# Issuing the first half's row maxima ahead of the store of the reciprocals, in a gated cross-attention and mixture-of-experts block

## The chip, the cores and the metric

The kernel runs on one core of one Trainium2 chip. The metric is the device time in microseconds (us) of one execution; lower is better. Times given as a median come from unprofiled runs, and the trace comes from one profiled execution.

## The reference

The block takes 32 sequences of 256 tokens with 256 features. Both sublayers add to the residual through a gate.

```python
def _L0_xattn_ref(query, key, value, Wq, bq, Wk, bk, Wv, bv, Wo, bo):   # 16 heads of 16
    q = _split_heads(query @ Wq + bq, B, S)
    k = _split_heads(key @ Wk + bk, B, S)
    v = _split_heads(value @ Wv + bv, B, S)
    score = jnp.einsum('bhqd,bhkd->bhqk', q, k) / np.sqrt(HEAD_DIM)
    weights = jax.nn.softmax(score, axis=-1)
    attn = jnp.einsum('bhqk,bhkd->bhqd', weights, v)
    ...
    return out @ Wo + bo

x = x + jnp.tanh(g_xattn[0]) * _L0_xattn_ref(_layernorm(x, axis=-1), ctx_1024, ctx_1024, ...)
x = x + jnp.tanh(g_ffn[0]) * _L0_ffn_ref(_layernorm(x, axis=-1), L0_ffn_router_w, L0_ffn_wg, L0_ffn_wu, L0_ffn_wd)
```

`_L0_ffn_ref` routes each token to 2 of 8 experts, keeps at most 1280 tokens for an expert, and computes `silu(g) * u` and the down projection for them. The change lies in the attention alone.

## The kernel before, in words

The program has two parts that follow each other: `attention` (about the first 830 us of the trace) and `experts`. Everything below is about `attention`.

Every engine runs the same pipelined loop over 32 sequences (`run`, L82): 37 numbered steps i with nine of them written out ahead (i = 0 to 8, and one for -1), 21 in a hardware loop of 7 trips of three (i = 9 to 29), and seven written out behind (i = 30 to 36). A sequence b passes through several steps: in step b its queries and keys are projected and split into a high and a low 16-bit part; in step b + 1 (`LAG_B`) the scores are computed with queries as rows, and VectorE takes the maximum of each row (`mx`, L825); in step b + 2 (`LAG_C`) TensorE computes the scores again with keys as rows, now with the maxima subtracted inside the product, ScalarE takes the exponential (`pT`, L695), and TensorE multiplies by the values; in step b + 3 the sums of the exponentials are turned into reciprocals; in step b + 4 they scale the result. A step does 8 pairs of heads, t = 0 to 7.

The order of work on each engine is the order in which its code is written; nothing is scheduled by a planner. Between engines there are only semaphore waits.

All transfers of the loop are issued by SyncE (SP), in one stream, in the order of `step` (L305). SP waits in place: a wait holds back every transfer written behind it. The transfers that matter here, in their order from the middle of step i to the start of step i + 1:

- `stack` (L303) copies the high and low parts of the keys into `ka`: four transfers `ka<-kh`, two `ka<-kl`.
- L386 to L391: SP waits until VectorE has computed the reciprocals (`rec`, at t = 6, L874), and stores them to DRAM, `rinv<-rec` (128 x 32 numbers, 16 KB).
- L392 to L397: SP waits until ScalarE has copied the transposed row maxima of heads t = 0 to 3 into `mrow` (`max_out`, L667, at t = 4), and `max_to_rows(rr, 0)` (L292) issues two small transfers `qa<-mrow`, which put the maxima into the last row of the operand `qa`. TensorE waits for these two (`m_stack[0]`, L544) before the first `key_scores` of step i + 1, L551.
- L398 to L405: SP waits until the store of the reciprocals has landed (`rec_out`), and reads them back, spread over the partitions, `rb<-rinv`.
- L406 to L411: `xr<-in_x`, the input of a later residual.
- In step i + 1: `xt<-in_x` and `cT<-in_ctx` (L311, L317), the inputs of later steps; and, when `x_out` says that the maxima of t = 4 to 7 are in `mrow` (L321), the other two `qa<-mrow`, `max_to_rows(rr, 1)`. These maxima are transposed by TensorE right after the first `key_scores` of step i + 1 (L583 to L585).
- Then the stacks of the queries (`qa<-qh`), the outputs, the sums `rsum<-u`, the eight transfers `uc<-u`, `qa<-ql`, `den<-rsum` (which brings the sums back for VectorE's reciprocals), and the stacks of the keys again.

The store of the reciprocals and the read of them are the two ends of one trip through DRAM, so SP's wait at L402 lasts until the store is complete.

Of the kernel before, what the change touches and what calls it, by code (L numbers as in the profile page):

```python
# [53 lines left out]
LAG_B, LAG_C, LAG_D, LAG_E = 1, 2, 4, 5  # L54
# [4 lines left out]
X_USES = (LAG_B + 1, LAG_E, LAG_B, LAG_E, -1)  # L59
P_K, P_V, P_O, P_Q = range(4)  # L60
X_MAX1, X_Z2, X_MAX0, X_ROUTE, X_Z = range(5)
# [8 lines left out]
def active(i, lag):  # L70

    return not isinstance(i, int) or 0 <= i - lag < B


def uses(i, lags, k):

    if isinstance(i, int):
        return sum(min(max(i - lag, 0), B) for lag in lags) + sum(active(i, lag) for lag in lags[:k])
    return i * len(lags) + (k - sum(lags))
# [13 lines left out]
def lagged(r, turn, lag):  # L93

    q = (r - lag) // NBUF
    return (r - lag) % NBUF, turn + q
# [12 lines left out]
def attention(nc, dram, wsel, ident, raw):  # L109
# [4 lines left out]
    with ExitStack() as es:  # L114
# [6 lines left out]
        def sem(name):  # L121
            return es.enter_context(nc.semaphore(name))
# [87 lines left out]
        x_mm, x_out = sem("x_mm"), sem("x_out")  # L210
# [66 lines left out]
        def alone(eng):  # L277

            eng.sem_inc(waited, 1)

        @block.sync
        def _(sp):
            sp.dma_start(xt[:, 0, :, :], token_rows(x, 0, D)).then_inc(x_in[0], 16)
            for dst, src in ((wq_sb, dram["wq"]), (wk_sb, dram["wk"]), (wv_sb, dram["wv"]), (wo_sb, dram["wo"]),
                             (rt_sb, dram["router"])):
                sp.dma_start(dst[:], src.rearrange("(c p) n -> p c n", p=P)).then_inc(const_in, 16)
            for dst, src in ((bq_raw, dram["bq"]), (bk_raw, dram["bk"])):
                sp.dma_start(dst[:], src).then_inc(const_in, 16)
            for dst, src in ((bv_sb, dram["bv"]), (bo_sb, dram["bo"]), (g_raw, dram["g_xattn"])):
                sp.dma_start(dst[:], src.partition_broadcast(P)).then_inc(const_in, 16)  # L290

            def max_to_rows(rr, half):  # L292

                for a in range(KC):
                    row = HROWS * a + KROWS
                    sp.dma_start(qa[rr][row:row + 1, 4 * half:4 * half + 4, :],
                                 mrow[4 * a:4 * a + 4, half, :]).then_inc(m_stack[half], 16)

            def stack(dst, n, src, done):

                for a in range(KC):
                    row = HROWS * a + HD * n
                    sp.dma_start(dst[row:row + HD, :, :], src[:, a, :]).then_inc(done, 16)  # L303

            def step(i, r, turn):  # L305
                if active(i, -2):

                    if due(i):
                        sp.wait_ge(z_done, i)
                    alone(sp)  # L310
                    sp.dma_start(xt[:, (r + 2) % NBUF, :, :], token_rows(x, i + 2, D)).then_inc(x_in[(r + 2) % NBUF], 16)  # L311
                if active(i, -1):

                    if due(i - 1):
                        sp.wait_ge(p_mm, uses(i - 1, P_USES, P_V) + 1)
                    alone(sp)
                    sp.dma_start(cT[:, (r + 1) % NBUF, :, :], token_rows(ctx_t, i + 1, S)).then_inc(c_in[(r + 1) % NBUF], 16)  # L317
                if active(i, LAG_B + 1):

                    rr, _ = lagged(r, turn, LAG_B + 1)  # L320
                    sp.wait_ge(x_out, uses(i, X_USES, X_MAX1) + 1)  # L321
                    alone(sp)
                    max_to_rows(rr, 1)
                if active(i, 0):

                    sp.wait_ge(qh_done, i + 1)
                    alone(sp)
                    if isinstance(i, int) and i < NBUF:
                        sp.wait_ge(mrow_set, KC * NBUF)
                    if due(i - 2):  # L330
                        sp.wait_ge(k_sc, PAIRS_B * (i - 2))
                    alone(sp)
                    stack(qa[r], 0, qh, q_stack)
                    stack(qa[r], 2, qh, q_stack)
                if active(i, LAG_E):
                    b = i - LAG_E
                    sp.wait_ge(x1_done, b + 1)
                    alone(sp)
                    sp.dma_start(token_rows(out, b, D), x1[:]).then_inc(x1_out, 16)
                if active(i, LAG_E + 1):  # L340

                    b = i - LAG_E - 1
                    rr, _ = lagged(r, turn, LAG_E + 1)
                    sp.wait_ge(wt_done, b + 1)
                    alone(sp)
                    sp.dma_start(token_rows(rows, b, ROW), zr[rr][:]).then_inc(rows_out, 16)
                if active(i, LAG_C + 1):

                    b = i - LAG_C - 1
                    rr, _ = lagged(r, turn, LAG_C + 1)  # L350
                    sp.wait_ge(u_done, 2 * b + 2)
                    for g in range(2):
                        sp.dma_start(rsum.rearrange("(j a c q) -> a j c q", j=4, a=2, c=KC)[g],
                                     u[HD:P:32, g:4:2, :]).then_inc(den_out, 16)
                    if due(b - 2):
                        sp.wait_ge(an_done, b - 2)
                    for g in range(2):
                        for j in range(4):
                            p0 = 32 * j + HD * g
                            sp.dma_start(uc[p0:p0 + HD, rr, :, :], u[32 * j:32 * j + HD, g:4:2, :]).then_inc(uc_in, 16)  # L360
                if active(i, 0):

                    sp.wait_ge(ql_done, i + 1)
                    alone(sp)
                    stack(qa[r], 1, ql, q_stack)
                if active(i, LAG_C + 1):

                    b = i - LAG_C - 1
                    sp.wait_ge(den_out, 32 * (b + 1))
                    if due(b):  # L370
                        sp.wait_ge(rec_done, b)
                    alone(sp)
                    sp.dma_start(den[:], rsum.rearrange("(p n) -> p n", p=P)).then_inc(den_in, 16)
                if active(i, 0):

                    sp.wait_ge(kh_done, i + 1)
                    alone(sp)
                    stack(ka[r], 0, kh, k_stack)
                    stack(ka[r], 1, kh, k_stack)
                    sp.wait_ge(kl_done, i + 1)  # L380
                    alone(sp)
                    stack(ka[r], 2, kl, k_stack)
                if active(i, LAG_C + 1):

                    b = i - LAG_C - 1
                    sp.wait_ge(rec_done, b + 1)  # L386
                    alone(sp)
                    if due(b):
                        sp.wait_ge(rb_in, 16 * b)
                    alone(sp)  # L390
                    sp.dma_start(rinv.rearrange("(p n) -> p n", p=P), rec[:]).then_inc(rec_out, 16)  # L391
                if active(i, LAG_B):  # L392

                    rr, _ = lagged(r, turn, LAG_B)
                    sp.wait_ge(x_out, uses(i, X_USES, X_MAX0) + 1)
                    alone(sp)
                    max_to_rows(rr, 0)  # L397
                if active(i, LAG_C + 1):  # L398

                    b = i - LAG_C - 1  # L400
                    rr, _ = lagged(r, turn, LAG_C + 1)
                    sp.wait_ge(rec_out, 16 * (b + 1))  # L402
                    alone(sp)
                    sp.dma_start(rb[:, rr, :, :], rinv.rearrange("(j n) -> j n", j=8).unsqueeze(1)
                                 .to_broadcast([8, HD, KC * S])).then_inc(rb_in, 16)  # L405
                if active(i, LAG_D - 1):  # L406
                    b = i - LAG_D + 1
                    if due(b):
                        sp.wait_ge(xb_done, b)
                    alone(sp)  # L410
                    sp.dma_start(xr[:], token_rows(x, b, D)).then_inc(xr_in, 16)  # L411

                if isinstance(i, int) and B <= i < B + PREP:

                    load_weights(sp, dram, raw, 0, i - B, raw_in0)

            run(sp, step)

            sp.wait_ge(wt_done, B)
            alone(sp)  # L420
            sp.dma_start(token_rows(rows, B - 1, ROW), zr[(B - 1) % NBUF][:]).then_inc(rows_out, 16)
            sp.wait_ge(raw_in0, 48)
            sp.wait_ge(x1_out, 16 * B)
            sp.wait_ge(rows_out, 16 * B)
# [1176 lines left out]
```

## Time and profile before

| what | value |
|---|---|
| median of three unprofiled runs | 1604.19 us (1598.98 to 1605.3) |
| profiled execution, its own time | 1598.62 us |
| span of the trace | 1596.8 us |
| mean granted TensorE clock | 0.924 of full speed |
| attention / experts, about | 830 us / 767 us |

The profiled execution's time exceeds its span by 1.8 us, for what lies around the span. The page's rows give, for each engine, busy time and what ended its idle time. The rows of SP list one issue each: SP's time is not counted as busy in the page, but each issue has a start and a duration, and the gap behind it is either the few instructions between two issues or a wait. What an issue's row lasts is the issue, not the transfer; the transfer's landing is a separate figure.

### The profile page before, as it was taken

What the parts mean: (1) busy time and instruction counts of PE and PEld (TensorE: products, weight loads), DVE (VectorE), ACT (ScalarE), POOL (GpSimd) and SP (SyncE); (2) the same over time, 40 slices, a digit from 0 to 9 for tenths busy, and PEclk for the clock granted to TensorE, in tenths of its full rate; (3) what the DMA queues carried; (4) which work ended last, traced back from release to release, by engine and by line L of the source; (5) the groups of instructions that cost most, each with busy time, mean ns of one, the idle gap of its engine ahead of it and who ended that gap; (6) DMA issues with size and microseconds to landing.
All of it is one profiled execution on the core that took longest, in us unless ns stands there. A gap on an engine that the chain in (4) does not pass through costs nothing. (4 is left out here: it accounts for less than half of the span.)

```text
span 1596.8 us, 34442 instructions
## 1 busy us (share of the span) xinstructions
PE 1345.4 (84%) x12245; PEld 997.3 (62%) x12245; DVE 1060.5 (66%) x2233; ACT 657.4 (41%) x1092; POOL 452.7 (28%) x451
## 2 busy tenths in 40 slices
PE   3888988988988988896731399999999999999995
PEld 2445544555545545553420188989898889898885
DVE  2767877888888878786438675747575566665432
ACT  1555555555555555554420033334343343333321
POOL 4122322322332232232110122333333333233322
PEclk9999999999999999998755599999999999999998
DMA  3233443443443333333332022332323232322121
GB/s 105 71 112 91 125 124 91 122 126 98 118 124 112 108 120 116 102 118 94 111 107 79 18 74 58 78 71 58 91 54 87 63 83 60 86 32 38 31 31 20
DMA packets 158160, 136.02 MB, mean 85 GB/s; under 512 B 28000, under 2 KB 147168, under 8 KB 158048
## 3 DMA queue, kind: packets, MB, share of 16 engines
q1 hardware_dynamic: 142688, 113.19, 24.0%
q0 software_dynamic: 15360, 21.31, 8.2%
q8 instruction: 74, 1.21, 0.3%
q14 instruction: 38, 0.31, 0.1%
HBM read 71.64 MB, written 28.97 MB: 63 GB/s over the span
## 5 line engine op out<-in xcount | busy, mean ns | idle before, releaser
L825 DVE TENSOR_REDUCE mx<-ps_s 128x4 f32<-128x1024 f32 x256 | 312.6, 1221 | 114.4 <-PE ps_s L536 111.0
L695 ACT ACTIVATE pT<-ps_k 128x1024 f32<-128x1024 f32 x256 | 261.7, 1022 | 239.3 <-PE ps_k L551 239.1
L1523 DVE SCALAR_TENSOR_TENSOR hs<-ps_u,sg 128x512 f32<-128x512 f32 x160 | 109.7, 689 | 260.5 <-ACT sg L1335 260.5
L1335 ACT ACTIVATE sg<-ps_g 128x512 f32<-128x512 f32 x160 | 95.5, 597 | 402.1 <-PE ps_u L1246 402.1
L1152 POOL DMA_INDIRECT out_rows<-y,sidx x80 | 135.4, 1693 | 419.5 <-DVE y L1509 187.3
L551 PE MATMUL ps_k<-qa,ka 49*128 49x256 f16 x1024 | 106.8, 289 | 100.9 <-DMA qa<-mrow 88.4
L1246 PE MATMUL ps_g<-zh,wh 128*128 128x256 f16 x640 | 174.9, 273 | 5.0 <-issue 2.0
L1260 PE MATMUL ps_y<-wh,hh 128*128 128x256 f16 x640 | 174.5, 273 | 2.8 <-DVE hl L1500 2.8
L1246 PE MATMUL ps_g<-zh,wl 128*128 128x256 f16 x640 | 175.0, 273 | 0.0
L1246 PE MATMUL ps_g<-zl,wh 128*128 128x256 f16 x640 | 174.9, 273 | 0.0
L1246 PE MATMUL ps_u<-zh,wh 128*128 128x256 f16 x640 | 174.6, 273 | 0.0
L1246 PE MATMUL ps_u<-zl,wh 128*128 128x256 f16 x640 | 174.5, 273 | 0.0
L1246 PE MATMUL ps_u<-zh,wl 128*128 128x256 f16 x640 | 174.5, 273 | 0.0
L1260 PE MATMUL ps_y<-wl,hh 128*128 128x256 f16 x640 | 174.4, 273 | 0.0
L1260 PE MATMUL ps_y<-wh,hl 128*128 128x256 f16 x640 | 174.4, 273 | 0.0
L565 PE MATMUL ps_v<-pT,va 128*32 128x256 f32 x2048 | 155.5, 426 | 1.1 <-ACT pT L695 1.1
L551 PEld LDWEIGHTS ps_k<-qa,ka 49*128 49x128 f16 x1024 | 29.8, 96 | 193.1 <-issue 79.6
L1136 POOL DMA_INDIRECT got<-rows,gidx x80 | 89.2, 1115 | 114.0 <-DVE sidx L1471 74.9
L493 POOL TENSOR_TENSOR ve<-mv,eps_sb 128x2 f32<-128x2 f32 x32 | 6.2, 194 | 387.5 <-DVE mv L885 387.5
L536 PE MATMUL ps_s<-ka,qa 48*128 48x256 f16 x1024 | 105.7, 286 | 7.8 <-DVE mx L825 7.6
L1500 DVE TENSOR_TENSOR hl<-hs,hh 128x512 f16<-128x512 f32 x160 | 109.5, 684 | 2.2
L1324 ACT CAST hh<-hs 128x512 f16<-128x512 f32 x160 | 98.1, 613 | 20.9 <-DVE hs L1523 20.8
(162 smaller groups left out, 2509.6 us busy)
## 6 DMA issues: line engine op xcount, KB each, us to landing
rows<-zr SPq DMA_DIRECT2D x32, 264.0 KB, 2.2
xt<-in_x SPq DMA_DIRECT2D x32, 256.0 KB, 3.9
cT<-in_ctx SPq DMA_DIRECT2D x32, 256.0 KB, 4.1
qa<-qh SPq DMA_DIRECT2D x128, 64.0 KB, 2.6
ka<-kh SPq DMA_DIRECT2D x128, 64.0 KB, 2.6
uc<-u SPq DMA_DIRECT2D x256, 32.0 KB, 2.0
rb<-rinv SPq DMA_DIRECT2D x32, 256.0 KB
xr<-in_x SPq DMA_DIRECT2D x32, 256.0 KB, 3.6
```

The lines of the kernel that those rows point to most:

```text
L536: last = nc.tensor.matmul(ps_s[:, a * 512 + c * S:a * 512 + (c + 1) * S], qa[rB][lo:lo + KROWS, t, c * P:(c + 1) * P], ka[rB][lo:lo + KROW ...
L551: last = nc.tensor.matmul(ps_k[:, a * 512 + c * S:a * 512 + (c + 1) * S], ka[rC][lo:lo + KROWS + 1, t, c * P:(c + 1) * P], qa[rC][lo:lo + ...
L565: last = nc.tensor.matmul(ps_v[g // 2][32 * j:32 * j + 32, (g % 2) * S:(g % 2 + 1) * S], va[:, rr, c, head_of(s), :], pT[:, (s // 2) % NPT ...
L695: nc.scalar.activation(pT[:, t % NPT, :, :, :].rearrange("p a c q -> p (a c q)"), ps_k[:], ACT.Exp, scale=SM_SCALE / M_SCALE).then_inc(p_d ...
L825: nc.vector.tensor_reduce(mx[:, t // 4, :, :, t % 4].rearrange("p c a -> p a c"), ps_s[:].rearrange("p (a c k) -> p a c k", a=KC, c=TC), A ...
L1152: nc.gpsimd.indirect_dma_start(out=out_rows, out_offset=bass.IndirectOffsetOnAxis(ap=sidx[ep][:, t:t + 1], axis=0), in_=y[par][:, c, :], i ...
L1246: last = nc.tensor.matmul(bank[:, h * CS:(h + 1) * CS], w[:, a:a + P], zz[:, c, :], start=(k == 0), stop=(k == len(terms) - 1))
L1260: last = nc.tensor.matmul(ps_y[par][:, c * D:(c + 1) * D], hx[:, f, c * P:(c + 1) * P], w[:, a:a + D], start=(k == 0), stop=(k == len(term ...
L1324: nc.scalar.copy(hh[par][:, 2 * m:2 * m + 2, :], hs[m % 2][:]).then_inc(hh_done, 1)
L1335: nc.scalar.activation(sg[m % 2][:], ps_g[m % 2][:].rearrange("p (c q) -> p c q", c=2), ACT.Silu, scale=1.0 / (Z_SCALE * W_SCALE)).then_in ...
L1500: nc.vector.tensor_tensor(hl[par][:, 2 * m:2 * m + 2, :], hs[m % 2][:], hh[par][:, 2 * m:2 * m + 2, :], ALU.subtract).then_inc(hl_done, 1)
L1523: nc.vector.scalar_tensor_tensor(out=hs[m % 2][:], in0=ps_u[m % 2][:].rearrange("p (c q) -> p c q", c=2), scalar=H_SCALE / (Z_SCALE * W_SC ...
```

## The change

Two blocks of SP's `step` change places. The wait for the maxima of t = 0 to 3 and the two transfers that it guards (`max_to_rows(rr, 0)`) now stand ahead of the wait for the reciprocals and their store. The wait for the store's landing and the read `rb<-rinv` follow the store directly. No instruction is added or removed, and no other engine's program changes.

```diff
@@ -380,6 +380,12 @@
                     sp.wait_ge(kl_done, i + 1)
                     alone(sp)
                     stack(ka[r], 2, kl, k_stack)
+                if active(i, LAG_B):
+
+                    rr, _ = lagged(r, turn, LAG_B)
+                    sp.wait_ge(x_out, uses(i, X_USES, X_MAX0) + 1)
+                    alone(sp)
+                    max_to_rows(rr, 0)
                 if active(i, LAG_C + 1):
 
                     b = i - LAG_C - 1
@@ -389,12 +395,6 @@
                         sp.wait_ge(rb_in, 16 * b)
                     alone(sp)
                     sp.dma_start(rinv.rearrange("(p n) -> p n", p=P), rec[:]).then_inc(rec_out, 16)
-                if active(i, LAG_B):
-
-                    rr, _ = lagged(r, turn, LAG_B)
-                    sp.wait_ge(x_out, uses(i, X_USES, X_MAX0) + 1)
-                    alone(sp)
-                    max_to_rows(rr, 0)
                 if active(i, LAG_C + 1):
 
                     b = i - LAG_C - 1
```

In SP's program before, the end of a step in the loop reads as follows (the waits that the first issue of a row carries stand in brackets; REGISTER_ALU rows compute a wait's value):

```order
218 L391 DMA rinv<-rec 128x32 [waits rb_in]
219 L395 REGISTER_ALU
220 L296 DMA qa<-mrow 1x4x256 [waits x_out]
221 L296 DMA qa<-mrow 1x4x256
222 L402 REGISTER_ALU
223 L404 DMA rb<-rinv 128x1x512 [waits rec_out]
```

The two transfers of maxima stand between the store and the read that waits for it. In SP's program now, the same place:

```order
218 L296 DMA qa<-mrow 1x4x256 [waits x_out]
219 L296 DMA qa<-mrow 1x4x256
220 L395 REGISTER_ALU [waits rec_done]
221 L397 DMA rinv<-rec 128x32 [waits rb_in]
222 L402 REGISTER_ALU
223 L404 DMA rb<-rinv 128x1x512 [waits rec_out]
```

Nothing is issued any more between the store and the read. On SP ahead of the loop, in the written-out steps, the same piece as a difference:

```order
 L303 DMA ka<-kl 16x8x256
-L391 DMA rinv<-rec 128x32 [waits rec_done,rb_in]
-L296 DMA qa<-mrow 1x4x256 [waits x_out]
-L296 DMA qa<-mrow 1x4x256
+L296 DMA qa<-mrow 1x4x256 [waits x_out]
+L296 DMA qa<-mrow 1x4x256
+L397 DMA rinv<-rec 128x32 [waits rec_done,rb_in]
 L404 DMA rb<-rinv 128x1x512 [waits rec_out]
```

The swap is in force wherever both blocks exist, in the thirty steps i = 3 to 32. In steps 33 and 34 only the store and the read exist, so nothing changes there.

## Rows read from the trace of the kernel before

**Rows 1.** The page, part 1: span, and busy time, share and instructions of TensorE.
```profile
span 1596.8 us, 34442 instructions
...
PE 1345.4 (84%) x12245; PEld 997.3 (62%) x12245; DVE 1060.5 (66%) x2233; ACT 657.4 (41%) x1092; POOL 452.7 (28%) x451
```

**Rows 2.** The page, part 5: key scores; busy, mean ns, idle before, releaser.
```profile
L551 PE MATMUL ps_k<-qa,ka 49*128 49x256 f16 x1024 | 106.8, 289 | 100.9 <-DMA qa<-mrow 88.4
```

**Rows 3.** Timeline of SP in the loop: start us, duration us, engine, line, transfer.
```profile
416.78 0.45 SPq L391 DMA_DIRECT2D rinv<-rec  x1
417.42 1.39 SPq L296 DMA_DIRECT2D qa<-mrow  x2
419.00 0.65 SPq L404 DMA_DIRECT2D rb<-rinv  x1
...
421.85 0.37 SPq L317 DMA_DIRECT2D cT<-in_ctx  x1
422.43 1.26 SPq L296 DMA_DIRECT2D qa<-mrow  x2
...
440.69 0.37 SPq L391 DMA_DIRECT2D rinv<-rec  x1
```

**Rows 4.** Waits of SP, 227 to 700 us, the only row: total, times, longest.
```profile
SPq L279 <- ACT mrow L667: 0.2, 1, 0.2
```

**Rows 5.** Timeline of SP: store of the reciprocals, first and last of the loop's 21.
```profile
227.40 0.36 SPq L391 DMA_DIRECT2D rinv<-rec  x1
...
697.75 0.45 SPq L391 DMA_DIRECT2D rinv<-rec  x1
```

**Rows 6.** Two steps: stretch, length, busy PE, PEld, DVE, ACT, POOL; clock, DMA share, GB/s.
```profile
396.80:420.00 23.20, 19.27 (x182) 11.52 (x184) 18.71 (x44) 12.75 (x22) 7.46 (x10) 0.99 0.40 116
420.00:443.70 23.70, 21.80 (x180) 12.76 (x180) 18.60 (x42) 12.88 (x22) 5.70 (x6) 0.87 0.39 113
```

**Rows 7.** Timelines of TensorE and ScalarE behind the maxima of rows 3; idle in brackets.
```profile
419.96 0.61 PE L551 MATMUL ps_k<-qa,ka 49*128 49x256 f16 x4 [3.46 <-DMA qa<-mrow]
...
421.63 0.37 ACT L667 ACTIVATE mrow<-ps_x 8x256 f16<-8x256 f32 x1
```

**Rows 8.** Timeline of SP in step 4, one of the written-out steps ahead of the loop.
```profile
109.10 0.45 SPq L391 DMA_DIRECT2D rinv<-rec  x1
109.66 1.36 SPq L296 DMA_DIRECT2D qa<-mrow  x2
111.14 0.63 SPq L404 DMA_DIRECT2D rb<-rinv  x1
...
112.91 0.40 SPq L317 DMA_DIRECT2D cT<-in_ctx  x1
113.93 1.24 SPq L296 DMA_DIRECT2D qa<-mrow  x2
```

**Rows 9.** Timeline of SP, step 33, where no maxima are issued between store and read.
```profile
788.66 0.34 SPq L391 DMA_DIRECT2D rinv<-rec  x1
790.14 0.67 SPq L404 DMA_DIRECT2D rb<-rinv  x1
```

**Rows 10.** Transfers that write `rinv`: from the start of the issue to the landing.
```profile
DMA to landing us min/median/max: 1.4/1.8/2.1
```

**Rows 11.** The page, part 6: stack of the keys' low parts; KB, median us to landing.
```profile
ka<-kl SPq DMA_DIRECT2D x64, 64.0 KB, 2.5
```

**Rows 12.** Timelines at the end of step 32: ScalarE, SP and TensorE.
```profile
763.20 0.36 ACT L667 ACTIVATE mrow<-ps_x 8x256 f16<-8x256 f32 x1
...
769.05 1.02 ACT L695 ACTIVATE pT<-ps_k 128x1024 f32<-128x1024 f32 x1
...
770.04 0.34 SPq L391 DMA_DIRECT2D rinv<-rec  x1
770.49 1.36 SPq L296 DMA_DIRECT2D qa<-mrow  x2
...
772.93 0.61 PE L551 MATMUL ps_k<-qa,ka 49*128 49x256 f16 x4 [3.53 <-DMA qa<-mrow]
```

**Rows 13.** Timeline of VectorE in the slower of these steps: the reciprocals.
```profile
439.52 0.34 DVE L874 RECIPROCAL rec<-den 128x32 f32<-128x32 f32 x1
```

## The prediction

> **What bounds the kernel now.** I read the page's busy times first. TensorE is busy for 84% of the span [rows 1], and the costliest groups of instructions name one large stall on it: the first key scores of a step were idle 100.9 us in all, 88.4 us of them until the transfers `qa<-mrow` landed [rows 2]. Read alone, this row says that TensorE is the bound and that earlier maxima would pay. So the next question is why these maxima are late, and that is read on their issuer. The timeline of SP through one step of the loop shows issue after issue: a store of 0.45 us, a gap of 0.19 us, two transfers in 1.39 us, a gap of 0.19 us, the read, and so on to the next store, 23.91 us later [rows 3]. Are these gaps waits? The view of SP's waits from 227 to 700 us has a single row, 0.2 us in total [rows 4], while 20 steps passed there in 697.75 - 227.40 = 470.35 us, 23.5 us a step [rows 5]. A stream that waited 0.2 us in some 470 us is the bound: in the loop **SP's issue time sets the period**, and TensorE's stall is what is left of that period when its own work is done. A step has 34 transfers, all from SP. TensorE's busy time in a step is 19.27 us at a granted clock of 0.99 and 21.80 us at 0.87 [rows 6], either way under the period.
>
> There is a second ring, close behind: from the first maxima's issue over TensorE and ScalarE to the second maxima's issue. In the loop the issue at 417.42 lets TensorE start at 419.96, and ScalarE ends its copy of the other maxima at 421.63 + 0.37 = 422.00 [rows 7], 4.58 us after the issue. SP came to that point at 421.85 + 0.37 = 422.22 and issued at 422.43 [rows 3], so SP was the later one, by about 0.2 us. In the written-out steps ahead of the loop it is the other way: SP was through with `cT` at 113.31, but issued at 113.93, 4.27 us behind the first maxima [rows 8]. There the ring through TensorE decides.
>
> **The change, part by part.** The moved block is two issues. The count of issues stays, so SP's own work stays. Two things move.
>
> First, the maxima come earlier. In the loop their issue takes the store's place, 417.42 - 416.78 = 0.64 us earlier [rows 3]; in the written-out steps 0.56 us earlier [rows 8]. As long as SP sets the period this shortens TensorE's path only, and what it gains is idle time further on.
>
> Second, the store comes later, by the two issues and a gap, and nothing is left between it and the read that waits for its landing. In the loop, count from the store's old place. Before, the read started at 419.00 - 416.78 = 2.22 us. Of these the issue and its gap take 0.64 us, and the maxima with theirs 1.58 us: the store's landing lay beside that work. Now the maxima take 1.39 + 0.19 = 1.58 us, the store starts there, and the read follows a landing later: at 1.58 + L, with L from the start of the store's issue to the read's. The loss is 1.58 + L - 2.22 = **L - 0.64 us a step**. This is an idle wait on the engine that sets the period, so it counts in full; behind it are queued, in this order, `rb`, `xr`, `xt`, `cT`, the second maxima, and every stack.
>
> What is L? The trace has the new order already, in step 33, where no maxima exist: 790.14 - 788.66 = 1.48 us [rows 9]. That is the low end, since nothing was issued just ahead of that store. The landings of this store are 1.4 us at the least, 1.8 in the median, 2.1 at the most [rows 10]; with the 0.08 us by which step 33's read followed its landing, the high end is L = 2.2, and the median would give 1.9. The median belongs to stores issued right behind the key stacks, whose own landing takes 2.5 us [rows 11]. Now two 2 KB transfers and 1.6 us lie between them, so I stay near the quiet row and take L = 1.6.
>
> The Trainium skill, page DMA: Bandwidth & Descriptors, section Queues, rings and completion order, says that a semaphore's increment lands only after every earlier write of the same DMA engine. That would explain 1.8 against 1.4 here, by stores that wait for the stacks ahead of them, and would bring L down to 1.48 once the stacks have landed: a sum of 16 us where 1.6 gives 19.3. The same page, section Anatomy of one DMA, puts about 2.0 us of fixed cost on a transfer, most of it the write's receipt; with that the sum would be some 32 us. The quiet row's 1.48 us speaks against the second.
>
> Loop: 21 steps x (1.6 - 0.64) = **+20.2 us**.
>
> Steps 3 to 8, written out: before, the second maxima were issued 113.93 - 109.10 = 4.83 us after the store's start. Now: the first maxima 1.36, a gap of 0.11, L = 1.6, then from the read's start to the end of `cT` 113.31 - 111.14 = 2.17, and a gap of 0.11: 5.35 us. The ring through TensorE would allow 4.27 us, so here the bound passes from TensorE to SP, and 0.52 us a step is lost: 6 x 0.52 = **+3.1 us**.
>
> Steps 30 to 32 come out the other way. SP has fewer transfers there (no `xt` and `cT` are left), so in steps 30 and 31 the ring through TensorE decides and gains the 0.56 us: **-1.1 us**. In step 32 there are no stacks either, and SP sat at the wait for the reciprocals until 770.04, with the maxima, which ScalarE had ready at 763.56, queued behind it. TensorE then stood idle for 3.53 us until 772.93 [rows 12]. Now the maxima go out at once; what is late next is the last exponential of the step, which frees the scores' buffer at 769.05 + 1.02 = 770.07. The gain is 772.93 - 770.07 = **-2.9 us**.
>
> Sum: 20.2 + 3.1 - 1.1 - 2.9 = **+19.3 us**. Against the profiled execution, 1598.6 us (span 1596.8 [rows 1] and 1.8 around it), that gives 1617.9. The median of the runs before is 5.6 us higher, so the same sum gives 1623.5 there; I forecast 1623.
>
> What hides the rest: the wait for the maxima, now earlier on SP, costs nothing, since ScalarE copies them at t = 4, in step 32 at 763.56, some 7 us ahead of the reciprocals. The reciprocals' wait gets later by 1.58 us and has more room: even in the step with the lower clock they were done at 439.52 + 0.34 = 439.86, and SP's issue came at 440.69 [rows 3, 13]. `rb` and `xr` come about 1 us later in a step, but are used only in the step behind.
>
> **Rivals.**
>
> *TensorE's stall is the true bound (faster).* The page's large row [rows 2] speaks for it. Its place is the ring through the first maxima. If the read's delay were absorbed, say by a store landing before SP reaches the read, the gain would be 21 x 0.64 + 6 x 0.56 + 4.0 = 20.8 us: 1583. The point from which it decides is L under 0.64 us in the loop; no landing was under 1.4 [rows 10], and SP had no wait to give up [rows 4].
>
> *A wash.* The delay is taken up by slack in SP's stream that the waits' view leaves out, such as instruction fetch at the loop's end, which a waiting SP might do meanwhile, and the tail gains its 4 us. Then 1596 to 1612. Against it: an issue does not get shorter because the one ahead came later.
>
> *Slower than forecast: TensorE's clock.* With a longer idle stretch each step the granted clock could fall further. From 0.99 to 0.87 the busy time rose by 2.5 us [rows 6]; at 0.75 it would be about 19.1 / 0.75 = 25.5 us (an estimate), over the new period of 24.5, and TensorE would set it: another 1 us and more a step, some 20 to 30 us in all, 1645 to 1650.
>
> *The change does nothing.* This is excluded by the program: the order on SP does change in thirty steps.
>
> **How the numbers follow.** The forecast's case gets 0.79, the clock case 0.05, the wash 0.09, the gain 0.07. The forecast's own bounds: L = 1.48 gives 21 x 0.84 + 6 x 0.40 = 20.0, and the tail may gain 7 us instead of 4.0, if TensorE, idle for less, also keeps its clock there; that is +13, or 1612 against the profiled execution. L = 2.2 gives 21 x 1.56 + 6 x 1.12 = 39.5, less nothing if the tail's gain is lost later: 1638 from the profiled execution, 1644 from the median. I cut the upper end at 1638 and put the lower at 1611; that holds about 0.8. About 0.5%, 8 us, is what a measurement of this kernel can tell from no change. Slower by more than that: 0.84. Within it: 0.09. Faster: 0.07.
>
> **What would show it.** Right: in SP's waits a new row on the landing of `rinv`, some 25 to 29 times, about 1 us each; the period of the loop 24.5 us, and read minus store near 1.6 us, with 1.39 us of maxima ahead of them; TensorE's idle time before the key scores larger in the loop, although its transfers come earlier, and gone in the step behind step 32. The sum fails if the period grows by less than L - 0.64 (then SP had slack), if L is at 1.9 (then each step costs 0.3 us more, 8 us in all), or if the busy time of TensorE in a step exceeds 23 us (the clock case). The direction fails if the period shrinks.

## The result and the profile after

| kernel | median us | lowest to highest | runs |
|---|---|---|---|
| before | 1603.49 | 1598.98 to 1605.3 | 4 |
| with the change | 1621.89 | 1620.09 to 1622.06 | 4 |

The ratio is 1.0116, with a 95% interval of 1.0094 to 1.0139: the changed kernel is slower by 18.4 us (15 to 22). The forecast was 1623 us in a range of 1611 to 1638.

The page after, parts 1 and 5, answers to [rows 1, 2]:

```profile
span 1620.1 us, 34442 instructions
...
PE 1357.2 (84%) x12245; PEld 1002.6 (62%) x12245; DVE 1062.3 (66%) x2233; ACT 654.9 (40%) x1092; POOL 452.3 (28%) x451
...
L551 PE MATMUL ps_k<-qa,ka 49*128 49x256 f16 x1024 | 108.1, 292 | 114.6 <-DMA qa<-mrow 84.1
```

The large row of [rows 2] got larger, from 100.9 to 114.6 us of idle time, although each step's transfers of maxima now go out earlier relative to SP's other work. The growth is not in the wait for the maxima, whose part fell from 88.4 to 84.1 us. In 20 steps of the loop TensorE waited 57.0 us for them before and 56.1 us after, while its waits at this line for the exponentials (`pT`, L695) rose from 0.5 to 15.0 us. The size of such a row alone does not say what sets the period. The waits of TensorE at this line, 20 steps of the loop, before (227 to 700 us) and after (236 to 724 us), are:

```profile
PE ps_k L551 <- DMA qa<-mrow: 57.0, 20, 3.9
PE ps_k L551 <- ACT pT L695: 0.5, 1, 0.5
```

```profile
PE ps_k L551 <- DMA qa<-mrow: 56.1, 20, 3.2
PE ps_k L551 <- ACT pT L695: 15.0, 16, 2.1
```

SP's timeline after, one step of the loop (start us, duration us, line, transfer), answers to [rows 3]:

```profile
431.27 1.38 SPq L296 DMA_DIRECT2D qa<-mrow  x2
432.85 0.34 SPq L397 DMA_DIRECT2D rinv<-rec  x1
434.35 0.66 SPq L404 DMA_DIRECT2D rb<-rinv  x1
...
437.22 0.37 SPq L317 DMA_DIRECT2D cT<-in_ctx  x1
437.81 1.26 SPq L296 DMA_DIRECT2D qa<-mrow  x2
...
456.01 1.38 SPq L296 DMA_DIRECT2D qa<-mrow  x2
```

From the slot of the store before (now the maxima's) to the read it is 434.35 - 431.27 = 3.08 us, where it was 2.22: 0.86 us more. Store to read is 1.50 us, with an issue of 0.34 us and then nothing for 1.16 us. SP's waits after, 227 to 715 us (total, times, longest), have this as their only row, in place of [rows 4]:

```profile
SPq L279 <- DMA rinv<-rec: 19.7, 20, 1.0
```

And the landing of the store, 236 to 724 us, from the start of its issue, where [rows 10] had 1.4/1.8/2.1 for the whole kernel:

```profile
DMA to landing us min/median/max: 1.4/1.4/1.4
```

The loop's period, from the first of its 21 stores to the last, is (724.73 - 236.69) / 20 = 24.40 us, against 23.52 by [rows 5]: 0.88 us a step, 18.6 us in 21 steps. The spans differ by more than the medians, 23.3 us. 2.2 us of that was there already at step 3, ahead of which nothing is changed (store's slot at 89.89 against 87.66), so it is not the change's; the other kernels of this study started there at 87.3 to 90.9 us.

### The profile page after: what moved, and what is told of

It reads as the page before. It is cut to its first block and busy times, and to the rows that moved or that the text cites. A ratio compares the mean times of both kernels' runs of the same rounds, so it can differ in the third digit from the quotient of the medians.

```text
span 1620.1 us, 34442 instructions
## 1 busy us (share of the span) xinstructions
PE 1357.2 (84%) x12245; PEld 1002.6 (62%) x12245; DVE 1062.3 (66%) x2233; ACT 654.9 (40%) x1092; POOL 452.3 (28%) x451
## 3 DMA queue, kind: packets, MB, share of 16 engines
q8 instruction: 74, 1.21, 0.3%
## 5 line engine op out<-in xcount | busy, mean ns | idle before, releaser
L695 ACT ACTIVATE pT<-ps_k 128x1024 f32<-128x1024 f32 x256 | 262.5, 1025 | 232.9 <-PE ps_k L551 232.7
L551 PE MATMUL ps_k<-qa,ka 49*128 49x256 f16 x1024 | 108.1, 292 | 114.6 <-DMA qa<-mrow 84.1
L1324 ACT CAST hh<-hs 128x512 f16<-128x512 f32 x160 | 98.2, 614 | 20.9 <-DVE hs L1523 20.7
```

Source lines behind the costliest of these rows:

```text
L551: last = nc.tensor.matmul(ps_k[:, a * 512 + c * S:a * 512 + (c + 1) * S], ka[rC][lo:lo + KROWS + 1, t, c * P:(c + 1) * P], qa[rC][lo:lo + ...
L695: nc.scalar.activation(pT[:, t % NPT, :, :, :].rearrange("p a c q -> p (a c q)"), ps_k[:], ACT.Exp, scale=SM_SCALE / M_SCALE).then_inc(p_d ...
L1324: nc.scalar.copy(hh[par][:, 2 * m:2 * m + 2, :], hs[m % 2][:]).then_inc(hh_done, 1)
```

## The experiments

All ran on the chip with the kernel before beside them, whose median was 1600.8, 1601.7 and 1600.8 us in the three groups. The loop's period is that of the stores of steps 9 to 29, (last - first) / 20.

| kernel | median us | ratio to before | 95% interval | loop period us |
|---|---|---|---|---|
| before | 1603.5 | | | 23.52 |
| the change | 1621.9 | 1.0116 | 1.0094 to 1.0139 | 24.40 |
| land_first | 1642.5 | 1.0253 | 1.0225 to 1.0281 | 24.80 |
| read_late | 1593.6 | 0.9947 | 0.9929 to 0.9966 | 23.44 |
| read_late_old_order | 1602.0 | 1.0011 | 0.9996 to 1.0025 | 23.53 |
| xr_between | 1599.7 | 0.9994 | 0.9983 to 1.0006 | 23.73 |
| one_more_issue | 1612.6 | 1.0075 | 1.0047 to 1.0104 | 24.08 |
| loop_only | 1616.2 | 1.0114 | 1.0065 to 1.0163 | 24.34 |
| ahead_only | 1605.5 | 1.0023 | 1.0006 to 1.0040 | 23.50 |
| behind_only | 1599.7 | 0.9987 | 0.9970 to 1.0004 | 23.54 |
| act_loads | 1598.3 | 0.9980 | 0.9964 to 0.9996 | 23.38 |
| act_loads_swap | 1577.7 | 0.9861 | 0.9826 to 0.9897 | 22.74 |
| act_loads_stores_swap | 1543.1 | 0.9629 | 0.9596 to 0.9663 | 21.42 |

The theory: SP's stream sets the period, and the change costs the part of the store's landing with no issue beside it. The rivals: TensorE's stall on the maxima is the bound; or the store's and maxima's order costs by itself. Most differences are under 2% of the time, so they rest on the intervals and on the loop's period, which one trace of each kernel gives.

### Is SP's issue time the bound?

`one_more_issue` is the kernel before with one transfer split in two.

```diff
-                    sp.dma_start(xr[:], token_rows(x, b, D)).then_inc(xr_in, 16)
+                    for c in range(TC):
+                        sp.dma_start(xr[:, c:c + 1, :], x[bass.ds(b * TC + c, 1), :, 0:D].rearrange("c p n -> p c n")).then_inc(xr_in, 16)
...
-                    pool.wait_ge(xr_in, 16 * (b + 1))
+                    pool.wait_ge(xr_in, 32 * (b + 1))
```

> The kernel before, with one load of SP's stream (xr) issued as two halves: the same bytes, one issue and its gap more in each step. Theory (SP's issue time sets the period): each of 21 loop steps is longer by 0.5 to 0.6 us, 24.0 to 24.1 us, and the time rises by 11 to 18 us, to 1614 to 1621. Rival (SP has slack, the period is set by TensorE and its stall): no change, the issue is absorbed, 1603 us.

Measured: a period of 24.08 us, 0.56 more, and 12 us more in all (0.75%). One issue of 0.4 us and its gap, on an engine that computes nothing, lengthens every step of the loop. There is no slack of that size in SP's stream there, and TensorE's idle time, 2.9 us a step before the first key scores, absorbs none of it. In steps 3 to 8, where SP waited for the second maxima before, the same issue costs nothing: 23.26 us a step against 23.29.

### Is it the exposed landing, or the maxima's place?

`land_first` leaves the order of before, but waits for the store's landing ahead of the maxima.

```diff
                     sp.dma_start(rinv.rearrange("(p n) -> p n", p=P), rec[:]).then_inc(rec_out, 16)
+                    sp.wait_ge(rec_out, 16 * (b + 1))
+                    alone(sp)
...
                     rr, _ = lagged(r, turn, LAG_C + 1)
-                    sp.wait_ge(rec_out, 16 * (b + 1))
-                    alone(sp)
                     sp.dma_start(rb[:, rr, :, :], ...
```

> The kernel before, with one wait moved: SP waits for the landing of the store of the reciprocals directly behind the store, ahead of the first maxima. The maxima are thus issued later than in either kernel, by 0.9 us against before and 1.5 us against the change, and the landing is as exposed as in the change. Theory (SP's stream sets the period, and the exposed landing is the whole cost): store to read takes 1.50 + 1.39 + 0.19 = 3.08 us, as in the change, so the loop's period is the change's 24.4 us and the time that of the change within 5 us, 1618 to 1626. Rival (when the maxima go out decides as well): the loop's period is another 0.9 to 1.5 us longer, 25.3 to 25.9 us, and the time 1640 us or more.

Measured: 1642.5 us, as the rival had it, but with a period of 24.80 us, between the two. The timeline of its SP shows why:

```profile
435.98 0.45 SPq L391 DMA_DIRECT2D rinv<-rec  x1
438.04 1.39 SPq L296 DMA_DIRECT2D qa<-mrow  x2
439.47 0.63 SPq L404 DMA_DIRECT2D rb<-rinv  x1
```

Its waits of SP, 230 to 700 us:

```profile
SPq L279 <- DMA rinv<-rec: 24.2, 19, 1.8
SPq L279 <- ACT mrow L667: 2.8, 9, 0.6
```

The wait for the landing is 1.27 us a time (24.2 / 19), against 0.99 in the change (19.7 / 20): the same store, issued right behind the key stacks, took 1.9 to 2.1 us to release SP in 19 of 20 steps (2.6 in one) instead of 1.50. Slot to read is 3.44 us in the mean of the loop, instead of 3.12. So of the loop's excess over the change, 0.40 us a step or 8.3 us, 0.32 is again an exposed landing, a longer one. The other 0.08 lies between the read and the second maxima, where SP waited 2.8 us in nine steps. The rest of the 20.6 us between the two lies where the loop isn't: 3 us in steps 3 to 8 (24.73 against 24.19 us a step), and 9 us behind the loop (step 29's store to step 34's takes 112.6 us, against 103.3 from the slot in the change). Whether the later maxima cost time there or the longer landing does, no run separates. My expectation of a time within 5 us of the change missed both parts.

`xr_between` is the change with one independent load moved between store and read.

```diff
                     sp.dma_start(rinv.rearrange("(p n) -> p n", p=P), rec[:]).then_inc(rec_out, 16)
+                if active(i, LAG_D - 1):
+                    ...
+                    sp.dma_start(xr[:], token_rows(x, b, D)).then_inc(xr_in, 16)
                 if active(i, LAG_C + 1):
...
                                  .to_broadcast([8, HD, KC * S])).then_inc(rb_in, 16)
-                if active(i, LAG_D - 1):
-                    ...
-                    sp.dma_start(xr[:], token_rows(x, b, D)).then_inc(xr_in, 16)
```

> The changed order with the load xr moved up by one place, between the store of the reciprocals and the read that waits for it. Theory (only the part of the landing with no issue beside it costs): 0.40 us of issue and 0.27 us of gap now lie beside the landing, the exposed rest falls from 0.86 to about 0.2 us a step, and the loop's period is 23.7 us instead of the change's 24.4; the time 1603 to 1610. Rival (the order of store and maxima costs by itself, by the queue or the maxima's place): the period stays within 0.2 us of 24.4 and the time at 1617 or more.

Measured: a period of 23.73 us, as expected, and its one row of SP's waits, 227 to 700 us, is

```profile
SPq L279 <- DMA rinv<-rec: 6.5, 20, 0.7
```

0.33 us a time instead of 0.99. The order of store and maxima is that of the change; 0.67 us of the 0.88 us are gone. The time, 1599.7 us, is 3 us under my range and equal to that of before. What the loop still loses (0.21 x 21 = 4.4 us) is won again behind it by the trace, where about 101 us pass from step 29's slot to step 34's store, against 106.0; why, is open (see below).

`read_late` puts all three loads between, and `read_late_old_order` does that to the order of before.

```diff
-                if active(i, LAG_C + 1):
-
-                    b = i - LAG_C - 1
-                    rr, _ = lagged(r, turn, LAG_C + 1)
...
 # in the next step, behind xt and cT
+                if active(i, LAG_C + 2):
+
+                    b = i - LAG_C - 2
+                    rr, _ = lagged(r, turn, LAG_C + 2)
+                    sp.wait_ge(rec_out, 16 * (b + 1))
+                    alone(sp)
+                    sp.dma_start(rb[:, rr, :, :], ...
```

> The changed order, maxima first and then the store, but the read of the reciprocals is issued behind the next three loads (xr, xt, cT), which do not depend on it. Theory (SP bound): 2.2 us of other issues again lie between store and read, the landing of 1.5 us is covered, no wait on it is left, and the loop's period is that of before, 23.5 us: 1600 to 1606 us. The maxima are still 0.64 us earlier, which gains at most the steps outside the loop, 0 to 6 us. Rival (TensorE's stall on the maxima is the bound, and the change hid a gain behind the exposed landing): the period falls by 0.64 us below that of before, 22.9 us, and the time by 17 to 20 us, to about 1585.

> The order of before (store, then maxima), with only the read of the reciprocals moved behind the three loads. It parts the gain of 7 us that the read_late kernel had over before into its two differences. Theory (the landing was covered before, so a later read gives nothing in the loop, and the gain came from earlier maxima in the written-out steps): within 3 us of before, and a loop period of 23.5 us. Rival (the later read is what gained): 5 to 9 us faster than before.

Measured: with the maxima first, 1593.6 us and a period of 23.44; with the store first, 1602.0 us and 23.53. `read_late`'s step in SP's timeline:

```profile
440.95 1.39 SPq L296 DMA_DIRECT2D qa<-mrow  x2
442.53 0.34 SPq L405 DMA_DIRECT2D rinv<-rec  x1
443.17 0.39 SPq L411 DMA_DIRECT2D xr<-in_x  x1
...
445.11 0.66 SPq L324 DMA_DIRECT2D rb<-rinv  x1
446.07 1.22 SPq L296 DMA_DIRECT2D qa<-mrow  x2
```

2.58 us lie between store and read, and the loop has no wait on `rinv` left. Maxima that are 0.6 us earlier gave less than 0.1 us a step in the loop, where the rival wanted 0.64. But the time fell by 0.53%, to 6 us under the range that I had expected, and not by the later read, whose twin is at 1.0011. It came outside the loop: from step 29's slot to step 34's store 98.2 us pass (795.32 - 698.68 + 1.58), against 106.0 in the kernel before.

### The three groups of steps apart

A condition in front of the two blocks chooses the order: the loop's steps, or those ahead of it, or those behind it.

```diff
-                if active(i, LAG_B):
+                if active(i, LAG_B) and swapped(i):     # ahead of the store
...
+                if active(i, LAG_B) and not swapped(i): # behind the store
# loop_only:   return not isinstance(i, int)
# ahead_only:  return isinstance(i, int) and i < PRO
# behind_only: return isinstance(i, int) and i >= PRO
```

> The change in the hardware loop alone, steps 9 to 29; the order of before in the written-out steps. Theory (each exposed landing costs 1.50 - 0.64 = 0.86 us and is paid 21 times): 18 us slower than before, 1617 to 1621, with a loop period of 24.4 us, and steps 3 to 8 at 23.3 us in the mean as before. Rival (part of the change's cost is made in the steps ahead, and the loop only passes it on): less than 15 us.

> The change in the written-out steps 3 to 8 alone. The prediction took 0.52 us a step, 3.1 us; the changed kernel's trace has 0.92 us a step there, 5.5 us. Theory (0.52 is the change's, the rest are stretched issues of that one execution): 2 to 4 us slower than before. Rival (0.92 us is the change's cost in these steps): 5 to 7 us slower.

> The change in steps 30 to 32 alone; the order of before in all others. Forecast of the prediction: 4.0 us faster than before, from maxima that no longer wait behind the reciprocals. The read_late kernel, whose tail is the same but for the read, gained 7.8 us there by its trace. Expected 1593 to 1598 where before is 1601. Rival (the tail's gain is lost again behind step 33, as the change's trace suggests, where it was 2 us): within 2 us of before.

Measured: loop +1.14%, which is +18 us (10 to 26), and a period of 24.34 us; ahead +0.23%, +3.7 us (1.0 to 6.4); behind -0.13%, -2.1 us (-4.8 to +0.6). The three sum to 20 us, and the whole change measured 18.4. The loop's part decides, but its size is the least certain: one of its four runs is 9 us above the next, the medians differ by 14.5 us only, which is under my range and would fit the rival's "less than 15", and the traces by 16.0. The period speaks for the theory: 0.82 us more a step, while steps 3 to 8, at 23.14 us, lost nothing. The part ahead lies nearer 0.52 us a step than 0.92, and its trace has 0.44 (maxima of step 3 at 88.26, store of step 9 at 230.66, so 23.73 us a step against 23.29), but its interval reaches both. The part behind missed my 1593 to 1598 and can't be told from nothing; its trace has 1.2 us (104.8 against 106.0).

One trace warns against reading that stretch as the swap's. In `loop_only`, whose steps 30 to 32 have the old order, 103.2 us pass from step 29's slot to step 34's store, 2.9 us less than before and as few as in the change (103.3).

### Where the wait stands decides what it costs

`act_loads` takes three loads off SP in steps 4 to 31 and has ScalarE issue them.

```diff
-                if active(i, -2):
+                if active(i, -2) and not by_act(i):     # and likewise for cT and xr
...
+                    if t == 3 and active(i, -2) and by_act(i):
+                        act.wait_ge(z_done, i)
+                        alone(act)
+                        act.dma_start(xt[:, (r + 2) % NBUF, :, :], ...
+                    ...
+                    if t == 6 and active(i, LAG_D - 1) and by_act(i):
+                        ...
+                        act.dma_start(xr[:], token_rows(x, b, D)).then_inc(xr_in, 16)
```

> The kernel before, with the three loads xr, xt and cT issued by ScalarE in steps 4 to 31 instead of SP: the same transfers, 2.0 us of issues and gaps less in SP's stream, about 1.2 us more on ScalarE, which was busy 12.8 us of a 23.3 us step. Theory (SP bound): SP's period falls to 21.5 us; TensorE's own path (2.5 us from maxima to the first product, then 17 to 21 us to the reciprocals, 0.6 us to the maxima again) is then about as long, so the period ends between 21.5 and 22.5 us and the time 28 to 56 us lower, 1547 to 1575. Rival (TensorE's stall is the bound): the period stays within 0.3 us of 23.5 and the time within 8 us of 1603.

Measured: 1598.3 us, 0.2% faster, and a period of 23.38: the rival's numbers. Two microseconds of issues less per step gave 0.14 us. The timeline of its SP between the first and the second maxima:

```profile
438.52 1.39 SPq L301 DMA_DIRECT2D qa<-mrow  x2
440.11 0.65 SPq L409 DMA_DIRECT2D rb<-rinv  x1
443.12 1.23 SPq L301 DMA_DIRECT2D qa<-mrow  x2
```

The same step on TensorE and ScalarE:

```profile
441.02 0.61 PE L556 MATMUL ps_k<-qa,ka 49*128 49x256 f16 x4 [3.58 <-DMA qa<-mrow]
...
442.67 0.36 ACT L672 ACTIVATE mrow<-ps_x 8x256 f16<-8x256 f32 x1
```

And its waits of SP, 230 to 700 us:

```profile
SPq L284 <- ACT mrow L672: 40.0, 21, 2.3
```

SP now waits 1.9 us a step for the second maxima, and these wait for the first. The step is a ring of two stretches. From the second maxima to the first, 18 to 19 us, SP only issues. From the first maxima to the second, the longer of two things decides: what SP has to issue there, or the way of the maxima over TensorE and ScalarE, 443.12 - 438.52 = 4.60 us. In the kernel before they were 0.2 us apart in the mean, which is why both views of it, SP without waits and TensorE with its stall, looked like the bound. The three loads lay in the second stretch, so taking them away gave no more than that 0.2 us.

`act_loads_swap` puts the change on top; the diff is that of the change.

> The change made on top of the kernel whose loads xr, xt and cT are issued by ScalarE in steps 4 to 31. There SP sat waiting 1.9 us a step for the second maxima, so the step is a ring of two stretches: SP's issues from the second maxima to the first, and the way from the first maxima over TensorE and ScalarE to the second, which takes 4.6 us whatever SP issues beside it. Theory (ring): with the three loads gone, SP's part of the second stretch with the change is 1.58 + 1.50 + 0.65 us and gaps, about 4.0 us, under 4.6, so the exposed landing costs nothing, while the maxima go out 0.6 us earlier: the period falls from 23.38 us to 22.7 or 22.8, and the time from 1598 to about 1580 (1575 to 1586). Rival (a wait of SP for a landing costs its length wherever it stands): the period rises by 0.9 us to 24.2, 1615 us or more.

Measured: 1577.7 us, 1.4% faster than before, where the same swap alone is 1.2% slower. Its period is 22.74 us, 0.64 less than without the swap. SP's timeline:

```profile
433.13 1.40 SPq L301 DMA_DIRECT2D qa<-mrow  x2
434.81 0.34 SPq L402 DMA_DIRECT2D rinv<-rec  x1
436.32 0.66 SPq L409 DMA_DIRECT2D rb<-rinv  x1
437.50 1.23 SPq L301 DMA_DIRECT2D qa<-mrow  x2
```

Its waits of SP, 230 to 680 us:

```profile
SPq L284 <- DMA rinv<-rec: 19.4, 20, 1.5
SPq L284 <- ACT mrow L672: 7.0, 17, 0.6
```

The wait for the store's landing is there as in the change, 0.97 us a time. It costs nothing, since SP then waits for the second maxima anyway. And the 0.64 us by which the maxima go out earlier are now in the period in full: the store has left the first stretch.

`act_loads_stores_swap` also hands the stores of finished rows to ScalarE, at t = 2. They stand in the first stretch.

```diff
+                    if t == 2 and active(i, LAG_E) and by_act(i):
+                        b = i - LAG_E
+                        act.wait_ge(x1_done, b + 1)
+                        alone(act)
+                        act.dma_start(token_rows(out, b, D), x1[:]).then_inc(x1_out, 16)
+                    ...
+                        act.dma_start(token_rows(rows, b, ROW), zr[rr][:]).then_inc(rows_out, 16)
```

> As before, with the two stores of finished rows (out_rows, rows) issued by ScalarE as well. These stand in the stretch from the second maxima to the first, which is SP's issue time alone. Theory (ring): taking 1.3 us of issues and gaps out of that stretch shortens the period by 1.3 us, from 22.7 to 21.4 us, unless TensorE's own step of 19.3 to 21.8 us comes first: 21.4 to 22.0 us, and a time of 1550 to 1568. It tells the two stretches apart, since three issues taken from the other one gave 0.14 us. Rival (something else than SP's issues sets this stretch): within 0.3 us of the period without it.

Measured: 1543.1 us, 3.7% faster than before, which no other kernel of the study reached. The period fell by 1.32 us, which is what the two issues and their gaps take. The busy times by stretch, 227 to 652 us (stretch, length, busy PE, PEld, DVE, ACT, POOL, TensorE's granted clock, DMA share, GB/s):

```profile
227.00:652.00 425.00, 387.78 (x3568) 227.04 (x3564) 370.68 (x873) 254.61 (x436) 129.66 (x158) 1.00 0.44 126
```

The granted clock is 1.00 of full speed here, against 0.93 in the loop of the kernel before. ScalarE had room for the five issues of some 0.4 us each: it was busy for 12.75 of 23.20 us in a step before [rows 6].

The two stretches of the ring, as means of 20 steps of the loop, from the starts of SP's issues, in us:

| kernel | second maxima to first | first maxima to second | step |
|---|---|---|---|
| before | 18.84 | 4.68 | 23.52 |
| the change | 18.19 | 6.22 | 24.41 |
| land_first | 20.19 | 4.62 | 24.80 |
| act_loads | 18.89 | 4.49 | 23.38 |
| act_loads_swap | 18.26 | 4.48 | 22.74 |
| act_loads_stores_swap | 16.96 | 4.47 | 21.43 |

The change took 0.65 us out of the stretch where SP only issues, by moving the store behind the maxima, and put 1.54 us into the other, where SP was already the later side. With the three loads gone SP waited 1.9 us a step there, which is room for the 1.54 us, and only the gain was left.

## Why the prediction was right, and where it missed

**The bound in the loop: right, with a gap.** "SP's issue time sets the period" holds for each lengthening of the stream, by 0.56 us for one issue and 0.86 for the exposed landing. As a statement on what a shorter stream gives, it fails between the first maxima and the second: I described the ring through TensorE as "close behind", but did not draw from it that SP's stream can be shortened between the two maxima by 0.2 us only. My expectation of `act_loads`, 28 us at the least, missed for this reason.

**The price of the exposed landing: right in kind, the term about a tenth high.** L was 1.50 us in every loop step, not 1.6. With 1.50 the term is 21 x 0.86 = 18.1 us; the period gave 18.6 and the loop alone 18 (10 to 26), for a predicted 20.2. One sign came for another reason than I gave: TensorE's idle time before the key scores grew, but by waits for the exponentials, not for the maxima. The quiet row of step 33, 1.48 us [rows 9], was the better price, not just the low end. By the Trainium skill, page DMA: Bandwidth & Descriptors, section Queues, rings and completion order, an increment lands only after the same DMA engine's earlier writes. The trace agrees: the store's landing is 1.4 us in each loop step of the change, where it starts 1.8 us after the last key stack's issue ended, and 1.8 in the median right behind the stacks, in the kernel before as in `land_first`. The runs don't show that this rule is the cause. The fixed cost of about 2.0 us, which the prediction took from the section Anatomy of one DMA, is given there for transfers that GpSimd issues; this store, issued by SP, landed in 1.4 us, and the measurement decides.

**Steps 3 to 8: right within a wide interval.** 3.1 us predicted, 3.7 us (1.0 to 6.4) measured alone. The bound passed there from TensorE to SP, as predicted: SP's waits for the second maxima, 2.3 us in five waits before, are gone, and six waits on `rinv`, 6.8 us in all, are there instead. The changed kernel's own trace has 0.9 us a step in these steps; in three of the six single issues or gaps were stretched, one of them a load of 1.21 us instead of 0.39.

**Steps 30 to 32: the mis-sized term, and a step that failed.** Predicted was -4.0 us; alone the steps gave -2.1 (-4.8 to +0.6), and 1.2 us by their trace. The 2.7 us of the change's own trace are no evidence for the term, since `loop_only` has as much without the swap. The step that failed is "The gain is 772.93 - 770.07": it counts the earlier start of step 33 as time won at the end. The maxima did go out early. SP, ScalarE and TensorE at the end of step 32 after the change, for [rows 12]:

```profile
785.68 1.35 SPq L296 DMA_DIRECT2D qa<-mrow  x2
...
791.33 0.34 SPq L397 DMA_DIRECT2D rinv<-rec  x1
...
791.51 0.39 PE L551 MATMUL ps_k<-qa,ka 49*128 49x256 f16 x4 [0.82 <-ACT pT L695]
793.69 0.38 PE L574 MATMUL ps_x<-ident,mx 128*8 128x128 f32 x2 [1.78 <-DVE mx L825]
```

VectorE in the same place:

```profile
792.42 1.22 DVE L825 TENSOR_REDUCE mx<-ps_s 128x4 f32<-128x1024 f32 x1
```

TensorE's first key scores started right behind the exponential, as predicted. But next on TensorE is the transposition of the second maxima, and VectorE finished those at 793.64, behind the reciprocals and the routing weights. TensorE waited 1.78 us there. Then step 33 ran at a lower granted clock than before. The two stretches, first of the kernel before, then of the change:

```profile
772.90:789.30 16.40, 13.78 (x118) 6.17 (x118) 3.19 (x17) 9.43 (x15) 3.38 (x4) 0.75 0.45 148
```

```profile
791.50:812.60 21.10, 16.17 (x118) 7.98 (x118) 5.81 (x27) 9.64 (x15) 3.39 (x4) 0.68 0.37 117
```

Each ends with the last key scores of step 33. The same 118 matmul records took 4.7 us longer, 2.4 of them in busy time at the lower clock and 2.3 in waits, which ate most of the 5.4 us that the step had started earlier (791.51 - 773.05 = 18.46 us behind step 32's first key scores, against 772.93 - 749.02 = 23.91).

**The sum.** 19.3 us predicted, 18.4 measured. The loop was put 1.6 to 2 us too dear, and the steps behind it some 2 us too cheap. The two misses offset each other, so that the sum comes within 1 us is in part luck, and the measured interval is 15 to 22 us.

**The rivals.** The clock case didn't come: 0.92 in the loop against 0.93. The wash and the gain did not come either, but the gain's mechanism exists. With SP's stream shorter between the two maxima, the earlier maxima were worth 0.64 us a step, just the size that I had given that rival. What I had named as its deciding point, a landing under 0.64 us, was too narrow: SP slack of the landing's size beside the ring does the same.

Left open: why the steps behind the loop gained 7.8 us in `read_late`, 2.9 in `loop_only` and 1.2 in `behind_only`. Exposed landings of three steps would make 2.6 us of the difference between the first and the last. For the rest, TensorE's granted clock in that stretch differs from kernel to kernel, 0.83 before, in the change and in `behind_only`, 0.86 in `loop_only` and 0.90 in `read_late`, and so do its waits; no run separates them.

## What to carry to other kernels

A wait in an in-order issue stream costs its exposed length only if the stream is what ends last in that stretch. So find the ring that the stream is part of, here SP to TensorE to ScalarE and back, cut it where it meets the other engines, and compare both sides of each stretch. Between a store and a read that waits for it, put issues that depend on neither; while the stream has no slack, taking one out of that place is paid even when it is the more urgent one. A row with a long idle time, such as TensorE's here, names the last to arrive, not the bound. A first test is whether the engine that releases it ever waits. It shows what a longer stream costs, not what a shorter one gives: SP waited 0.2 us in 470 us, and 2 us of issues less gave 0.14 us a step.

## What the runs showed of the hardware that I had not expected

In the loop the store of 16 KB landed in 1.4 us when two small transfers lay between it and the key stacks, and in 1.7 to 2.1 us right behind them. Its issue too was shorter, 0.34 against mostly 0.45 us. So the landing's price went with what had been issued just ahead, or with the 1.8 us that had passed since; no run tells the two apart.

TensorE's granted clock rose from 0.93 to 1.00 when its wait for the maxima shrank from 2.9 us a step (57.0 us in 20 steps) to 0.8 (17.3 us in 21). No run separates the two: the whole step was shorter as well. `act_loads_stores_swap` gained 59 us by the medians and 53.6 by the spans of the traces. Of the latter, 42 us are the loop's 20 periods, 9 lie ahead of step 9, and 3 behind step 29's slot.
